# A four-layer graph network: layer 3's mask-times-sh tiles made in layer 0 and kept in DRAM, and one tile for the node sums and squares

### What is the reference?

```python
def layer0(h, src, dst, edge_weight):            # messages weighted by edge_weight
    neighbor = segment_sum(edge_weight[:, None] * h[src], dst)
    ...
def layer3(h, src, dst, edge_sh, edge_rbf):      # h = (h0: 64, h1: 64 x 3)
    tpw = mlp(edge_rbf).reshape(-1, 4, C)
    x0, x1 = up0[src], up1[src]
    m0e = tpw[:,0]*x0*sh0 + tpw[:,3]*einsum('ecx,ex->ec', x1, sh1)*inv3
    m1e = tpw[:,1][:,:,None]*x0[:,:,None]*sh1[:,None,:] + tpw[:,2][:,:,None]*x1*sh0
    msg0, msg1 = segment_sum(m0e, dst), segment_sum(m1e, dst)
    o0, o1 = node_update(msg0, msg1, h0, h1)
    mu = mean(o0, 0); var = mean((o0 - mu)**2, 0)
    n0 = (o0 - mu) * rsqrt(var + eps) * gamma0 + beta0
    nrm1 = mean(sum(o1*o1, -1) / 3, 0)
    n1 = o1 * rsqrt(nrm1 + eps) * gamma1
    return concatenate([n0, n1])
```

### What does the change do?

In layer 0 VectorE multiplies each group's plain mask by `sh` into a staging tile, before it multiplies the mask by `edge_weight` in place, and ScalarE's queue stores the product in DRAM (192 KB for a group of three tiles). In layer 3 VectorE makes no masks; ScalarE's queue loads the stored products into the ring, two groups ahead. The `sh` loads move from layer 3 to layer 0. The node sums: ScalarE writes the 64 plain columns and the squares of the other 192 into one tile, and VectorE adds that tile once instead of adding two tiles.

```diff
+        hot4_dram = nc.dram_tensor("hot4", [NI + 1, NG, P, 3 * 4 * WIN], F32, kind="Internal").ap()
+        hot4_stage = arena[:, 11 * MW:14 * MW].rearrange("p (t k w) -> p t k w", t=RING * 3, k=4)
@@ sp_edges
+                if l == 0 and nw == 1:
+                    for half in range(2):
+                        sp_sh(sp, half, i + 1, lambda k: (hot4_made, i * NG + k))
@@ pe_sum
+            if l == 3 and nw == 1:
+                pe.wait_ge(hot4_in[k % RING], (it - a) * 32 + (k // RING) * 16 + 16)
+            else:
+                pe.wait_ge(hot_ready, (it * NG + k) * nw + (w + 1))
@@ ve_hot
+            if l == 0 and nw == 1:
+                slot = ring_of(k)
+                ve.wait_ge(hot_part, part)
+                ve.wait_ge(sh_in[k // 3], i * 16 + 16)
+                ve.wait_ge(hot4_out[k % RING], (i * 2 + k // RING) * 16 + 16)
+                pass_waits(ve)
+                ve.tensor_tensor(hot4_stage[:, slot:slot + n, :, :], hot[:, t0:t0 + n, :].unsqueeze(2).broadcast_to([P, n, 4, WIN]),
+                                 sh[:, t0:t0 + n, :].unsqueeze(3).broadcast_to([P, n, 4, WIN]), ALU.mult).then_inc(hot4_made, 1)
+                ve.wait_ge(hot4_made, i * NG + k + 1)
             if l == 0:
                 ve.wait_ge(hot_part, part)
                 ve.tensor_tensor(hot[:, t0:t0 + n, :], hot[:, t0:t0 + n, :],
@@ ve_node_sums
             ve.wait_ge(o_copied, b + 1)
-            ve.wait_ge(o_summed, (b + 1) * 2)
+            ve.wait_ge(o_summed, b + 1)
             ve.tensor_tensor(o_sum[0:m, :], o_sum[0:m, :], t_out[0:m, :], ALU.add).then_inc(o_summed, 1)
-            ve.wait_ge(o_sqd, b + 1)
-            ve.tensor_tensor(o_sq[0:m, :], o_sq[0:m, :], h_new[0:m, :], ALU.add).then_inc(o_summed, 1)
@@ ve_edges
                 if l == 3:
-                    if k == 0:
-                        ve_hot(ve, l, it, 0, 0, 1)
                     ve_u(ve, i, it, k, 1)
                 node(2 * k)
-                if l == 3 and k + 1 < NG:
-                    ve_hot(ve, l, it, k + 1, 0, 1)
@@ new functions of ScalarE
+        def act_hot4_out(act, i, k):
+            t0, n = GROUPS[k]
+            act.wait_ge(hot4_made, i * NG + k + 1)
+            act.dma_start(hot4_dram[bass.ds(i, 1), k, :, 0:n * 4 * WIN].rearrange("a p n -> (a p) n"),
+                          hot4_stage[:, ring_of(k):ring_of(k) + n, :, :].rearrange("p t k w -> p (t k w)")).then_inc(hot4_out[k % RING], 16)
+        def act_hot4_in(act, i, k):
+            n = GROUPS[k][1]
+            act.dma_start(hot4[:, ring_of(k):ring_of(k) + n, :, :].rearrange("p t k w -> p (t k w)"),
+                          hot4_dram[bass.ds(i, 1), k, :, 0:n * 4 * WIN].rearrange("a p n -> (a p) n")).then_inc(hot4_in[k % RING], 16)
@@ act_o
-            act.copy(t_out[:, :], ps_node[:, 1, :]).then_inc(o_copied, 1)
-            act.activation(h_new[:, :], ps_node[:, 1, :], ACT.Square).then_inc(o_sqd, 1)
+            act.copy(t_out[:, 0:C], ps_node[:, 1, 0:C])
+            act.activation(t_out[:, C:D], ps_node[:, 1, C:D], ACT.Square).then_inc(o_copied, 1)
@@ act_edges
                 elif l == 3:
                     node(2 * k)
                     act_parts_behind(act, it, k, first)
+                    if k or not first:
+                        act_hot4_in(act, *((i, k + 2) if k + 2 < NG else (i + 1, k + 2 - NG)))
                     node(2 * k + 1)
                 else:
+                    if l == 0 and k == 0:
+                        act_hot4_out(act, i, 0)
+                    if l == 0 and k + 1 < NG:
+                        act_hot4_out(act, i, k + 1)
                     node(2 * k)
...
```

More of the change, by code:

```diff
@@ L121, in build @@
         m1, m2, m3 = m_sums[0:2 * 16, 0:P], m_sums[:, P:2 * P], m_sums[:, 2 * P:3 * P]
-        o_sum, o_sq = m_sums[:, 0:D], m_sums[:, D:2 * D]
+        o_sum = m_sums[:, 0:D]
         m4_hi = sb("m4_hi", [P, D])
@@ L241, in build @@
         zg_out = sem("zg_out")
+        hot4_made = sem("hot4_made")
+        hot4_out = [sem(f"hot4_out{j}") for j in range(RING)]
+        hot4_in = [sem(f"hot4_in{j}") for j in range(RING)]
         zg_in = [sem(f"zg_in{j}") for j in range(len(EARLY))]
@@ L296, in build @@
         o_copied = sem("o_copied")
-        o_sqd = sem("o_sqd")
         o_kept = sem("o_kept")
@@ L385, in sp_indices, with sp_sh, sp_edges @@
             sp.dma_start(idx[:, t0:t0 + n], io["src"][:, bass.ds(i * TPI + t0, n)]).then_inc(idx_in[half], 16)
-        def sp_sh(sp, half, i, it, nw):
+        def sp_sh(sp, half, i, used):
             t0, n, groups = HALVES[half]
-            if it is not None:
-                sp.wait_ge(hot_ready, (it * NG + groups[-1] + 1) * nw)
+            if used is not None:
+                sp.wait_ge(*used(groups[-1] + 1))
                 pass_waits(sp)
             sp.dma_start(sh[:, t0:t0 + n, :], io["sh"][:, bass.ds(i * TPI + t0, n), :]).then_inc(sh_in[half], 16)
-        def sp_edges(sp, l, it, i, more):
+        def sp_edges(sp, l, it, i, nw, more):
             for m in MLP_IN[l]:
@@ L425, in sp_edges_3, with used @@
         def sp_edges_3(sp, it, i, nw, left):
+            def used(k):
+                return hot_ready, (it * NG + k) * nw
             if left:
@@ L431, in sp_edges_3 @@
                 sp_r3(sp, i + 1, 0)
-                sp_sh(sp, 0, i + 1, it, nw)
+                if nw > 1:
+                    sp_sh(sp, 0, i + 1, used)
                 sp_r3(sp, i + 1, 1)
@@ L436, in sp_edges_3 @@
                 sp_indices(sp, 0, i + 2, it + 2)
-            if left:
-                sp_sh(sp, 1, i + 1, it, nw)
+            if left and nw > 1:
+                sp_sh(sp, 1, i + 1, used)
         def sp_raw(sp, i, groups):
@@ L496, in sp_layer_3 @@
                 sp_indices(sp, half, 0, a)
-                sp_sh(sp, half, 0, None, nw)
+                if nw > 1:
+                    sp_sh(sp, half, 0, None)
             sp.wait_ge(zg_read, NI * 2 + 2)
@@ L519, in sp_layer @@
                 sp_indices(sp, half, 0, a if l else None)
+                if l == 0 and nw == 1:
+                    sp_sh(sp, half, 0, None)
             with sp.Fori(a, z - 1) as it:
-                sp_edges(sp, l, it, it - a, True)
-            sp_edges(sp, l, z - 1, z - 1 - a, False)
+                sp_edges(sp, l, it, it - a, nw, True)
+            sp_edges(sp, l, z - 1, z - 1 - a, nw, False)
         def pool_setup(pool):
@@ L612, in pe_sum @@
                 pe.wait_ge(u_done, (it - a) * NG + k + 1 + NG)
-            pe.wait_ge(hot_ready, (it * NG + k) * nw + (w + 1))
+            if l == 3 and nw == 1:
+                pe.wait_ge(hot4_in[k % RING], (it - a) * 32 + (k // RING) * 16 + 16)
+            else:
+                pe.wait_ge(hot_ready, (it * NG + k) * nw + (w + 1))
             pe.wait_ge(parts_out, (it * NG + k) * nw + w + NG * nw)
@@ L908, in pe_final @@
         def pe_final(pe):
-            pe.wait_ge(o_summed, 2 * NB + 2)
-            pe.matmul(ps_edge[:, 0, 0:D], ones[:, :], o_sum[:, :], start=True, stop=True)
-            pe.matmul(ps_edge[:, 1, 0:D], ones[:, :], o_sq[:, :], start=True, stop=True).then_inc(f_mm, 1)
+            pe.wait_ge(o_summed, NB + 1)
+            pe.matmul(ps_edge[:, 0, 0:D], ones[:, :], o_sum[:, :], start=True, stop=True).then_inc(f_mm, 1)
             pe.wait_ge(f_step, FIN["var_part"])
@@ L1393, in ve_final @@
             step("var_part", ve.tensor_tensor(fin[0:LAST, 2, 0:C], fin[0:LAST, 2, 0:C], sq[0:LAST, NB - 1, :], ALU.add))
-            step("nrm", ve.tensor_reduce(fin[:, 4, C:2 * C], ps_edge[:, 1, C:D].rearrange("p (c x) -> p c x", x=3), AX_X, ALU.add))
+            step("nrm", ve.tensor_reduce(fin[:, 4, C:2 * C], ps_edge[:, 0, C:D].rearrange("p (c x) -> p c x", x=3), AX_X, ALU.add))
             step("nrm_mean", ve.tensor_scalar(fin[:, 4, C:2 * C], fin[:, 4, C:2 * C], float(1.0 / (3.0 * n_nodes)), None, ALU.mult))
@@ L1582, in act_o @@
             act.wait_ge(o_mm, b + 2)
-            act.wait_ge(o_summed, (b + 1) * 2)
-            act.copy(t_out[:, :], ps_node[:, 1, :]).then_inc(o_copied, 1)
-            act.activation(h_new[:, :], ps_node[:, 1, :], ACT.Square).then_inc(o_sqd, 1)
+            act.wait_ge(o_summed, b + 1)
+            act.copy(t_out[:, 0:C], ps_node[:, 1, 0:C])
+            act.activation(t_out[:, C:D], ps_node[:, 1, C:D], ACT.Square).then_inc(o_copied, 1)
             act.copy(acc[:, :, bass.ds(b * P, P)], ps_node[:, 1, :].rearrange("p (h c) -> p h c", h=2)).then_inc(o_kept, 1)
@@ L1604, in act_close @@
                 act_zg_out(act, l, layer_its[l][1] - 1)
+            if l == 0:
+                for k in range(2):
+                    act.dma_start(hot4_dram[NI, k, :, :], hot4_stage[:, ring_of(k):ring_of(k) + 3, :, :].rearrange("p t k w -> p (t k w)")).then_inc(hot4_out[k], 16)
             if l >= 2:
@@ L1659, in act_layer @@
                     act.wait_ge(s_pstore_t[half], stored(half))
+            if l == 1 and nw == 1:
+                for j in range(RING):
+                    act.wait_ge(hot4_out[j], (NI * 2 + (j < 2)) * 16 + 16)
```

(14 more changed lines are left out.)

### What does the profiler show before the change?

How to read it: one execution, slowest core, us unless ns; L and a number is a source line. 1 busy time by engine, 2 the same in 40 slices (tenths; PEclk the granted TensorE clock), 3 DMA queues, 4 the chain that set the end, 5 groups by cost and what they waited for, 6 DMA issues and landing times.

```text
span 5018.9 us, 116603 instructions
## 1 busy us (share of the span) xinstructions
PE 4344.3 (87%) x29767; PEld 2832.2 (56%) x29963; DVE 2796.3 (56%) x7953; ACT 2167.4 (43%) x4605; POOL 3257.3 (65%) x3346
## 2 busy tenths in 40 slices
PE   2899999999899999998899999899978888888883
PEld 1455555555455555554666666666656666666662
DVE  5344444444333333333566666666657888888886
ACT  2455555555345555554555555555541111111110
POOL 0777777776677777775666565666637677677761
PEclk7888898888889899888999999999988888888886
DMA  5555555555466666665555555555535555555552
GB/s 192 153 163 159 155 163 157 164 155 161 142 186 190 186 192 192 187 189 172 155 150 151 152 152 152 151 149 152 152 105 154 154 152 147 150 151 152 147 151 76
DMA packets 498849, 791.98 MB, mean 158 GB/s; under 512 B 157173, under 2 KB 366454, under 8 KB 498678
## 3 DMA queue, kind: packets, MB, share of 16 engines
q0 software_dynamic: 159936, 436.95, 30.9%
q1 hardware_dynamic: 199094, 181.07, 12.3%
q10 hardware_dynamic: 139776, 173.47, 10.6%
HBM read 636.96 MB, written 154.14 MB: 158 GB/s over the span
## 4 chain that ended last, share of the span: by engine, by line
PE 61%; DVE 12%; issue 11%; DVEq 6%; DMA 3%; POOL 3%; ACT 3%; SPq 0%; ACTq 0%; POOLq 0%
PE ps_fold L643 9%; PE ps_sum L622 8%; PE ps_edge L668 7%; PE ps_edge L855 6%; PE ps_node L568 4%; PE ps_node L569 4%; PE ps_edge L679 3%; POOL rows L552 3%; PE ps_sum L631 2%; PE ps_edge L684 2%; PE ps_edge L688 2%; PE ps_edge L687 2%; PE ps_edge L686 2%; DVEq L1305 2%; PE ps_sum L626 2%
## 5 line engine op out<-in xcount | busy, mean ns | idle before, releaser
L552 POOL DMA_INDIRECT rows<-table,idx x3332 | 3254.9, 977 | 1577.3 <-issue 1009.2
L1463 ACT COPY parts<-ps_sum 96x256 f32<-96x256 f32 (+1 forms) x1176 | 429.6, 365 | 1680.1 <-PE ps_sum L631 982.1
L643 PEld LDWEIGHTS ps_fold<-stacked,parts 96*128 96x128 f32 (+1 forms) x4704 | 671.1, 205 | 580.1 <-issue 354.9
L643 PE MATMUL ps_fold<-stacked,parts 96*128 96x32 f32 (+1 forms) x4704 | 754.9, 285 | 235.6 <-DVE acc L1060 210.6
L1060 DVE TENSOR_TENSOR acc<-acc,ps_fold 128x64 f32 x1176 | 258.0, 219 | 732.3 <-PE ps_fold L643 642.2
L622 PE MATMUL ps_sum<-rows,hot 128*32 128x256 f32 x4998 | 617.2, 431 | 21.7 <-DMA rows<-table,idx 20.0
L668 PE MATMUL ps_edge<-arena,m_sums 128*128 128x384 f32 (+1 forms) x882 | 440.9, 615 | 112.1 <-DVE zg_stage L1083 86.7
L1105 DVE SCALAR_TENSOR_TENSOR rows<-ps_edge,ew,rows 128x256 f32<-128x256 f32 x539 | 260.8, 484 | 345.0 <-PE ps_edge L688 290.4
L855 PE MATMUL ps_edge<-zeros,ident 128*128 128x512 bf16 x1274 | 404.7, 423 | 19.0 <-issue 11.2
L1506 ACT ACTIVATE rows<-rows 128x768 f32<-128x768 f32 (+1 forms) x294 | 237.7, 809 | 326.6 <-DVE rows L1105 323.3
L622 PEld LDWEIGHTS ps_sum<-rows,hot 128*32 128x32 f32 x4998 | 137.7, 113 | 352.7 <-issue 309.8
(11 more groups left out here) (199 smaller groups left out, 7831.6 us busy)
## 6 DMA issues: line engine op xcount, KB each, us to landing
r<-arena ACTq DMA_DIRECT2D x294, 192.0 KB
r_sb<-r SPq DMA_DIRECT2D x294, 192.0 KB
rows<-table,idx POOLq DMA_INDIRECT x3332
zg<-zg_stage ACTq DMA_DIRECT2D x98, 384.0 KB
early_sb<-zg SPq DMA_DIRECT2D x98, 384.0 KB
arena<-in_raw SPq DMA_DIRECT2D x296, 96.0 KB
h_t_in<-h_t ACTq DMA_DIRECT2D x196, 128.0 KB
early_sb<-in_raw SPq DMA_DIRECT2D x196, 96.0 KB
```

The lines of the kernel that those rows point to most:

```text
L552: pool.indirect_dma_start(rows[:, t, :], None, table[l], bass.IndirectOffsetOnAxis(ap=idx[:, t:t + 1], axis=0)).then_inc(rows_in[k], 16)
L643: mm = pe.matmul(ps_acc[:, c, :], parts[0:n * WIN, k % 2, c * P:(c + 1) * P], stacked[0:n * WIN, :], start=True, stop=True, skip_group_che ...
L1463: act.copy(parts[0:n * WIN, k % 2, :], ps_parts[0:n * WIN, :]).then_inc(parts_out, 1)
```

### What were the times without the change?

| what | value |
|---|---|
| time, median of 3 | 5018.05 us (5012.48 to 5030.12) |
| profiled execution, its own time | 5020.83 us |
| its span in the profile | 5018.9 us |
| granted TensorE clock, mean | 0.881 |
| TensorE busy | 4344.3 us (87%) |
| VectorE busy | 2796.3 us (56%) |
| ScalarE busy | 2167.4 us (43%) |
| GpSimd busy | 3257.3 us (65%) |

### What did the forecast say?

In layers 0 and 3 TensorE waits for VectorE once per iteration; GpSimd is layer 3's next limit. 5018 - 108 (layer 3) + 110 (layer 0) - 1 (end) = 5019, put at 5024 us for the clock; range 4960 to 5085 us.

### What happened to the run time?

The kernel now needs 4.2% more time.

| | before | after |
|---|---|---|
| time, median | 5018.13 us | 5227.27 us (5216.28 to 5231.97, 4 runs) |
| ratio | | 1.042, 95% interval 1.0393 to 1.0447 |
| span of the profiled execution | 5018.9 us | 5230.1 us |
| mean granted clock | 0.881 | 0.865 |

What follows compares the result with a forecast made beforehand.

Steps and rivals of the forecast that it cites:

- the 5 us set aside for the clock: Layer 0: a longer wait may cost TensorE granted clock, so the sum of 5019 us was raised to 5024 us.
- Layer 3's gain of 108 us: Layer 3: without masks on VectorE most of TensorE's 2.8 us wait goes; 2.2 us less per iteration, times 49.
- GpSimd's limit of 21.2 us per iteration in layer 3: Layer 3's next limit: 17 gathers of 0.99 us with 0.26 us of issue each; 21.7 us per iteration taken.
- Layer 0's cost of 110 us: Layer 0: three sh products ahead of the zg_stage copies, 2.0 us per iteration, 100 us, plus 10 us for later stores.
- 10 us for late stores: Layer 0: later stores on ScalarE's queue, which the staging ring waits for, cost 10 us more.
- Traffic: Layers 0 and 3: some 50 GB/s more in either layer, which should hide.
- Node sums: Layer 3: VectorE loses 0.4 us of node sums, besides nearly 5 us of masks per iteration.

### Why was the prediction wrong?

The forecast was no change, a gain in layer 3 cancelled by a loss in layer 0 of the same size. The kernel became 4.2% slower (5018.13 to 5227.27 us). Of the 203 us between the forecast of 5024 us and the result, some 107 are a gain in layer 3 that did not come, 87 a loss in layer 0 that was sized too small, and 15 the hand-overs between layers; the 5 us set aside for the clock go the other way.

**Main cause.** In layer 0 three of VectorE's new products of masks and sh stand at the start of an iteration in front of two things that TensorE waits for: the copies of zg_stage, which free PSUM for its next MLP product, and the add for the last but one group, which its fold waits for. TensorE's wait for the copies rose from 1.44 to 3.94 us per iteration, and layer 0 from 1116 to 1313 us. With the products and without the stores layer 0 took 1311 us; with the stores and without the products 1193 us; and with everything kept, but the loads of the window starts, the copies and the add put ahead of two of the three products, 1153 us, and the kernel 5055 instead of 5227 us. The copies alone, put ahead of all three, left the layer at 1312 us: TensorE then waited 4.7 us for the add instead.

**Layer 3's gain of 108 us: the step that failed.** The prediction took TensorE's waits for VectorE, 2.0 us for the add and 0.8 us for the products u in each iteration, and let most of them vanish with the masks, and the iteration shrink by 2.2 us. They fell from 109.4 to 98.6 us for 40 iterations, and layer 3 took 1157.0 us after 1157.8 (the same layer 3 code took 1147 us in two kernels that differed in layer 0 only, so at best 11 us were gained). Two things were overlooked. The first mask of an iteration with its product by sh filled time in which VectorE has to wait for TensorE anyway (that wait is now 1.0 us), and between the node update and the add the loads of the window starts remained, with 1.27 us of idle VectorE where it had been 0.97. And what was shortened did not shorten the iteration, which stayed at 23.6 us on the average of the layer and at a granted clock of 0.86. The loads of the window starts moved into VectorE's idle time brought the layer to 1046 us; the same move with the masks still on VectorE left it at 1155 us. So what the change does in layer 3 as a whole is worth 109 us, but only together with the move: neither was enough by itself. Why one of the two alone brings next to nothing is open: with the move alone TensorE's two waits fell to 89.3 us and its idle time in the layer by 20 us, but its busy time for the same work rose by 17 us.

**GpSimd's limit of 21.2 us per iteration in layer 3.** Right, but not reached by the change. With the window starts moved the iteration took 21.4 us, and GpSimd waited 14 us in the layer.

**Layer 0's cost of 110 us: right in place, too small in size.** The prediction put three products of 0.56 us and 0.12 us behind each into VectorE's chain, 2.0 us per iteration, and 10 us for late stores. The cost was 197 us. TensorE's wait rose by 2.5 us, since each product also waits for the mask before it (0.36 us in the first group, 0.17 and 0.18 in the next two): 2.5 times 49 is 123 us. h_t_in, a load among the 192 KB stores of ScalarE's queue, lands later, and TensorE waits 0.66 us for it in an iteration, where it had waited next to nothing: 0.66 times 49 is 32 us. From 600 to 700 us the chain that ended last ran through this load four times, for 3.9 to 4.4 us each, and before the change not once in the same stretch. The prediction had a term for late stores, and none for this load. The third term, TensorE's clock, was put at 5 us and is the worst sized: TensorE was busy 1088 us instead of 1031 us for the same work, 58 us. Its two products behind the longer wait took 1.64 us instead of 0.91. The three come to 213 us and the layer lost 197, so they overlap; TensorE's idle time rose by 139 us in all.

**The clock.** In layer 0 the longer waits came with a granted clock of 0.84 instead of 0.89; in layer 3, once the window starts had moved, the shorter ones with 0.97 instead of 0.86, and 87 of the 111 us won lie in TensorE's busy time. The Trainium skill, page "TensorE: Matmul & The Clock Gate", Part 1, says that the slow clock is the default and that activity releases it. These traces agree in direction: the layers with less waiting mostly had the higher clock. But what the clock gives back is no fixed price: in layer 0 the order of the copies alone changed the clock from 0.84 to 0.87 and left the time at 1312 us, and the products without the stores had less idle time than the changed kernel (189 against 225 us), a lower clock (0.82) and the same time.

**Traffic.** It was taken to hide. In layer 3 it does: DMA share 0.71 and 216 GB/s in the layer at 1046 us. In layer 0 the stores alone, without the products, left the layer at 1193 us after 1116: not hidden. They act at least through the late load of h_t_in; how much is the traffic itself was not separated. In the changed kernel this cost does not show in the total, since 1311 us without stores is the same as 1313 us with them.

**Node sums.** Adding one tile instead of two was put at 0.4 us of VectorE in an iteration of layer 3 and no time of its own. It was not tried by itself. In the changed kernel all of the change together moved layer 3 by 0.8 us; what share the node sums have in the 109 us that appear once the window starts are moved is not known.

### What carries over to other kernels?

An in-order engine that is busy 42% of a layer can still be what the layer waits for: look for what the busiest engine waits for next and count what stands in front of it in program order, for every consumer and not only the first. Work moved to such an engine belongs behind these: reordering it so, with the loads of the window starts hidden as well, took 160 us off one layer. Count a small load in the same queue as new stores too: here it came to stand on the chain that ended last. Before counting a removed instruction as gained time, look at whether its engine was waiting at that place anyway, and at what still stands between it and the consumer.

### What did the runs show of the hardware?

Relief and burden of the same engine did not translate evenly into time here. In layer 3 two partial shortenings of one chain (masks away; window starts moved) gave 0.8 and 2.7 us of 1158 each by itself, within the 10 us by which the same layer 3 code differed between executions, and 112 us together, with the granted clock going from 0.86 to 0.97. In layer 0 two burdens gave 77 us (stores) and 195 us (products) by themselves and 197 us together, where two executions of the kernel before's layer 0 differ by 34 us. Three kernels had this layer at 1311 to 1313 us with TensorE busy 1046, 1088 and 1121 us at granted clocks of 0.87, 0.84 and 0.82: a busier TensorE at a lower clock did not make the layer longer.
